# Local attention: score matmuls of two heads alternate between the row halves, units taken two at a time

### Which function is being tuned?

```python
# x: (16, 2048, 1024)
x = x + global_attention(layernorm(x))            # 16 heads, causal
def local_layer(x):                                # applied twice, 8 heads of 64
    q, k, v = split(shift_token(x) @ wqkv)         # to heads
    q, k = rotary_xpos(l2norm(q) * qs, l2norm(k) * ks)
    # windows of 512: queries of window w see keys of windows w-1 and w
    sim = einsum('bhwid,bhwjd->bhwij', q * 8, look_around(k))
    sim = where((i < j) | (i > j + 512) | (j == -1), -max, sim)
    x = x + (softmax(sim) @ look_around(v)) @ wo
    h = layernorm(shift_token(x)) @ w1 + b1        # then a * gelu(g), @ w2
    return x + ...
x = x + local_layers(layernorm(x))
```

### Which lines change?

Both heads of a pair, units u and u+1, are now scored in one go in the steps with even `u`. For each `qt` their matmuls alternate between rows 0 to 63, which go to pA, and rows 64 to 127, which go to pB; the mask matmuls, which read all 128 rows, come in twos behind them. So pA holds the even head and pB the odd one, where they held even and odd `qt`, and both accumulators must have been read before the next `qt` begins. Step `u` (even) is now: the scores of units u and u+1, the turns of u and u+1, the values of u-2; the odd step has the values of u-2 alone. VectorE's loop is changed in the same way. GpSimd's transfer of the maxima additionally waits until the earlier user of the same query tile has read it. The branch for w = 0 (left out below) is changed in the same manner.

```diff
--- before.py
+++ after.py
@@ -694,6 +694,10 @@
         for u in range(16):
             U = 16 * G + u
             po.wait_ge(S["b_mev"], U + 1)
+            if u >= 2:
+                po.wait_ge(S["b_z"], b_z0(G, u - 1))
+            elif G > 0:
+                po.wait_ge(S["b_z"], b_z0(G, 0))
             po.dma_start(out=K.qtlB2[u % 2][64:65, 0:512], in_=K.m4bB2[u % 2]
                          ).then_inc(S["b_m0" if u % 2 == 0 else "b_m1"], 16)
 
@@ -804,56 +808,69 @@
 
 
 def pe_b_scores(pe, K, S, l, w, u):
+
     G = 4 * l + w
     U = 16 * G + u
-    s, h = u // NH_B, u % NH_B
-    ch, r0 = h // 2, 64 * (h % 2)
+    s, ch = u // NH_B, (u % NH_B) // 2
     new = K.kring[w % 2][ch]
     old = K.kring[(w + 1) % 2][ch]
+    c0 = s * 512
     if u == 0:
         pe.wait_ge(S["b_on"], 8 * (G + 1))
     for qt in range(4):
-        pq = K.pA if qt % 2 == 0 else K.pB
-        q = K.qraw[ch][r0:r0 + 64, s * 512 + qt * 128:s * 512 + (qt + 1) * 128]
-        if 4 * U + qt - 1 > 0:
-            pe.wait_ge(S["b_r"], 4 * U + qt - 1)
+        j = 4 * U + 2 * qt
+        qs = slice(c0 + qt * 128, c0 + (qt + 1) * 128)
+        n_old = 512 - qt * 128
+        if j > 1:
+            pe.wait_ge(S["b_r"], j)
         if w > 0:
-            n_old = 512 - qt * 128
             if n_old > 128:
-                pe.matmul(pq[:, 128:n_old], q, old[r0:r0 + 64, s * 512 + qt * 128 + 128:s * 512 + 512],
-                          start=True, stop=True)
+                for r0, pq in ((0, K.pA), (64, K.pB)):
+                    pe.matmul(pq[:, 128:n_old], K.qraw[ch][r0:r0 + 64, qs],
+                              old[r0:r0 + 64, c0 + qt * 128 + 128:c0 + 512], start=True, stop=True)
             if qt > 0:
-                pe.matmul(pq[:, n_old:512], q, new[r0:r0 + 64, s * 512:s * 512 + qt * 128], start=True, stop=True)
-            pe.matmul(pq[:, 0:128], q, old[r0:r0 + 64, s * 512 + qt * 128:s * 512 + qt * 128 + 128],
-                      start=True, stop=False)
-            pe.matmul(pq[:, 0:128], K.identb, K.mcu, start=False, stop=True)
-            pe.matmul(pq[:, 512:640], q, new[r0:r0 + 64, s * 512 + qt * 128:s * 512 + (qt + 1) * 128],
-                      start=True, stop=False)
-            pe.matmul(pq[:, 512:640], K.identb, K.mcl, start=False, stop=True).then_inc(S["b_sc"], 1)
+                for r0, pq in ((0, K.pA), (64, K.pB)):
+                    pe.matmul(pq[:, n_old:512], K.qraw[ch][r0:r0 + 64, qs], new[r0:r0 + 64, c0:c0 + qt * 128],
+                              start=True, stop=True)
+            for r0, pq in ((0, K.pA), (64, K.pB)):
+                pe.matmul(pq[:, 0:128], K.qraw[ch][r0:r0 + 64, qs],
+                          old[r0:r0 + 64, c0 + qt * 128:c0 + qt * 128 + 128], start=True, stop=False)
+            for pq in (K.pA, K.pB):
+                pe.matmul(pq[:, 0:128], K.identb, K.mcu, start=False, stop=True)
+            for r0, pq in ((0, K.pA), (64, K.pB)):
+                pe.matmul(pq[:, 512:640], K.qraw[ch][r0:r0 + 64, qs], new[r0:r0 + 64, qs], start=True, stop=False)
+            for pq in (K.pA, K.pB):
+                pe.matmul(pq[:, 512:640], K.identb, K.mcl, start=False, stop=True).then_inc(S["b_sc"], 1)
...
 def ve_b_maxima(ve, K, S, l, w, u):
     U = 16 * (4 * l + w) + u
     for qt in range(4):
-        pq = K.pA if qt % 2 == 0 else K.pB
-        ve.wait_ge(S["b_sc"], 4 * U + qt + 1)
-        ve.reduce_max(out=K.mstB2[u % 2][:, qt:qt + 1], in_=pq[:, 0:640 if w > 0 else qt * 128 + 128],
-                      axis=AX.X, negate=True).then_inc(S["b_r"], 1)
+        for par in range(2):
+            pq = K.pA if par == 0 else K.pB
+            ve.wait_ge(S["b_sc"], 4 * U + 2 * qt + par + 1)
+            ve.reduce_max(out=K.mstB2[par][:, qt:qt + 1], in_=pq[:, 0:640 if w > 0 else qt * 128 + 128],
+                          axis=AX.X, negate=True).then_inc(S["b_r"], 1)
 
 
 def pe_b_turn(pe, K, S, l, w, u):
     U = 16 * (4 * l + w) + u
-    pe.wait_ge(S["b_r"], 4 * U + 4)
+    pe.wait_ge(S["b_r"], 8 * (U // 2) + 8)
     if U > 0:
         pe.wait_ge(S["b_mev"], U)
-    if U > 1:
-        pe.wait_ge(S["b_be"], U - 1)
+    if U > 3:
+        pe.wait_ge(S["b_be"], U - 2 if u % 2 == 0 else U - 3)
     pe.transpose(K.pFf[0:4, 0:128], K.mstB2[u % 2][:, 0:4], K.identf).then_inc(S["b_t"], 1)
 
 
@@ -905,7 +922,7 @@
     pe.matmul(K.pE[0:65, :], K.zcB[64:65, 0:65], K.ktlB2[0][64:65, 0:512], start=False, stop=True
               ).then_inc(S["b_av"], 1)
     pe.wait_ge(S["b_rc"], U + 1)
-    pe.wait_ge(S["b_mev"], 16 * G + min(u + 2, 16))
+    pe.wait_ge(S["b_mev"], 16 * G + min(u + (4 if u % 2 == 0 else 3), 16))
     pe.matmul(K.pFf[0:64, 0:512], K.ones64[64:65, :], K.rrbB[64:65, :], start=True, stop=True
               ).then_inc(S["b_bc"], 1)
 
@@ -1009,10 +1026,11 @@
         pe_b_qkv(pe, K, S, l, w)
         pe_b_rot(pe, K, S, l, w)
         for u in range(18):
-            if u < 16:
+            if u < 16 and u % 2 == 0:
                 pe_b_scores(pe, K, S, l, w, u)
-            if 1 <= u < 17:
-                pe_b_turn(pe, K, S, l, w, u - 1)
+            if u % 2 == 0 and u < 16:
+                pe_b_turn(pe, K, S, l, w, u)
+                pe_b_turn(pe, K, S, l, w, u + 1)
             if u >= 2:
                 pe_b_values(pe, K, S, l, w, u - 2)
         pe_b_out(pe, K, S, l, w)
...
```

More of the change, by code:

```diff
@@ L833, in pe_b_scores @@
+            for pq in (K.pA, K.pB):
[4 more added lines that the diff above has]
+                pe.matmul(pq[:, 512:640], K.identb, K.mcl, start=False, stop=True).then_inc(S["b_sc"], 1)
         else:
             if qt > 0:
-                pe.matmul(pq[:, 0:qt * 128], q, new[r0:r0 + 64, s * 512:s * 512 + qt * 128], start=True, stop=True)
@@ L836, in pe_b_scores @@
-            pe.matmul(pq[:, qt * 128:(qt + 1) * 128], q,
-                      new[r0:r0 + 64, s * 512 + qt * 128:s * 512 + (qt + 1) * 128], start=True, stop=False)
-            pe.matmul(pq[:, qt * 128:(qt + 1) * 128], K.identb, K.mcl, start=False, stop=True).then_inc(S["b_sc"], 1)
+                for r0, pq in ((0, K.pA), (64, K.pB)):
+                    pe.matmul(pq[:, 0:qt * 128], K.qraw[ch][r0:r0 + 64, qs], new[r0:r0 + 64, c0:c0 + qt * 128],
+                              start=True, stop=True)
@@ L841, in ve_b_maxima @@
+            for r0, pq in ((0, K.pA), (64, K.pB)):
+                pe.matmul(pq[:, qt * 128:(qt + 1) * 128], K.qraw[ch][r0:r0 + 64, qs], new[r0:r0 + 64, qs],
+                          start=True, stop=False)
+            for pq in (K.pA, K.pB):
+                pe.matmul(pq[:, qt * 128:(qt + 1) * 128], K.identb, K.mcl, start=False, stop=True
+                          ).then_inc(S["b_sc"], 1)
 def ve_b_maxima(ve, K, S, l, w, u):
@@ L1027, in ve_b @@
         for u in range(18):
-            if u < 16:
+            if u < 16 and u % 2 == 0:
                 ve_b_maxima(ve, K, S, l, w, u)
-            if 1 <= u < 17:
-                ve_b_turn(ve, K, S, l, w, u - 1)
+            if u % 2 == 0 and u < 16:
+                ve_b_turn(ve, K, S, l, w, u)
+                ve_b_turn(ve, K, S, l, w, u + 1)
             if u >= 2:
```

### What did one profiled run look like?

One profiled execution on the slowest core, in us unless ns is written; L12 is line 12 of the kernel. 1 busy time (PEld: TensorE's weight loads), 2 busy tenths in 40 slices (PEclk: granted clock), 3 DMA queues, 4 the chain that ended last, 5 costly groups with the idle time before them and its releaser, 6 DMA issues.

```text
span 10830.7 us, 88588 instructions; the slowest of 8 cores (10788.8 to 10830.7 us)
## 1 busy us (share of the span) xinstructions
PE 6878.4 (64%) x26848; PEld 2766.8 (26%) x26848; DVE 3542.1 (33%) x6382; ACT 2161.9 (20%) x3892; POOL 229.4 (2%) x420
## 2 busy tenths in 40 slices
PE   0677777477777645565572688574574756288766
PEld 0322222132222212232230233231231312033333
DVE  1443433544434333323334311013333333511122
ACT  0023333102333212222221111001231322111100
POOL 0000000000000000000000000000000000000000
PEclk9865555685555665565655899885656555699877
DMA  7100000400000121010102122431101011122333
GB/s 142 51 6 8 8 8 30 132 31 7 7 7 9 48 93 43 14 55 6 51 8 69 39 47 47 119 112 45 53 8 50 21 37 43 47 47 47 79 136 110
DMA packets 363081, 520.34 MB, mean 48 GB/s; under 512 B 87060, under 2 KB 196756, under 8 KB 357012
## 3 DMA queue, kind: packets, MB, share of 16 engines
q1 hardware_dynamic: 266132, 417.88, 11.9%
q0 software_dynamic: 68608, 60.07, 3.9%
q10 hardware_dynamic: 27904, 36.72, 1.6%
HBM read 350.72 MB, written 178.27 MB: 49 GB/s over the span
## 4 chain that ended last, share of the span: by engine, by line
PE 53%; DVE 14%; DMA 14%; ACT 10%; issue 7%; ACTq 1%; DVEq 0%; SPq 0%; POOL 0%; POOLq 0%
PE pA L1087 5%; PE pB L1087 4%; PE pE L494 4%; DMA hg_d<-hgst 3%; PE pA L1184 3%; ACT ztA L512 3%; PE pC L481 3%; PE pB L1184 3%; PE pE L903 2%; DVE mstA L421 2%; PE pA L334 2%; DMA hgt<-hg_d 2%; PE pA L711 2%; PE pB L711 2%; PE pB L334 2%
## 5 line engine op out<-in xcount | busy, mean ns | idle before, releaser
L1087 PE MATMUL pA<-hlB,w1c 128*128 128x512 bf16 x2816 | 710.1, 410 | 220.9 <-DVE hgst L1124 186.8
L1087 PE MATMUL pB<-hlB,w1c 128*128 128x512 bf16 x2816 | 636.5, 379 | 0.0
L512 ACT ACTIVATE ztA<-pC 128x512 bf16<-128x512 f32 (+1 forms) x640 | 354.8, 554 | 1124.5 <-PE pC L481 729.0
L1184 PE MATMUL pA<-hgt,w2b 128*128 128x512 bf16 x1408 | 341.5, 407 | 347.4 <-DMA hgt<-hg_d 227.6
L530 DVE COPY rbcA<-pFb 64x512 f32<-64x512 f32 x128 | 87.4, 683 | 1340.0 <-PE pFb L500 1340.0
L1087 PEld LDWEIGHTS pA<-hlB,w1c 128*128 128x128 bf16 x2816 | 290.5, 104 | 618.8 <-issue 339.4
L481 PE MATMUL pC<-qtlA,ktlA 65*128 65x512 bf16 (+2 forms) x640 | 322.4, 504 | 198.5 <-ACT ztA L512 198.2
L494 PE MATMUL pE<-ztA,Vg 128*65 128x512 bf16 (+3 forms) x1280 | 438.7, 519 | 0.8
L943 DVE COPY rbcB<-pFb 64x512 f32<-64x512 f32 x128 | 87.4, 683 | 1066.7 <-PE pFb L909 1066.7
L1124 DVE SCALAR_TENSOR_TENSOR hgst<-pA,c_b,g2st 128x512 bf16<-128x512 f32 x176 | 132.1, 750 | 824.2 <-ACT g2st L1104 457.0
L923 ACT ACTIVATE ztB<-pC 128x128 bf16<-128x128 f32 (+1 forms) x448 | 199.1, 444 | 975.4 <-PE pC L893 908.6
(11 more groups left out here) (282 smaller groups left out, 10890.7 us busy)
## 6 DMA issues: line engine op xcount, KB each, us to landing
hg_d<-hgst SPq DMA_DIRECT2D x44, 1024.0 KB, 8.6
hgt<-hg_d SPq DMA_DIRECT2D x16, 2816.0 KB, 15.8
ytB<-yA_d SPq DMA_DIRECT2D x16, 2052.0 KB, 16.6
ytilB<-yB_d SPq DMA_DIRECT2D x16, 2052.0 KB, 8.5
ytil<-yB_d SPq DMA_DIRECT2D x16, 2052.0 KB, 20.5
yB_d<-ynew SPq DMA_DIRECT2D x16, 2048.0 KB, 10.0
wcB<-wbB_q SPq DMA_DIRECT2D x96, 256.0 KB, 2.7
w1c<-w POOLq DMA_DIRECT2D x44, 512.0 KB, 9.0
```

Source lines behind the costliest of these rows:

```text
L512: se.activation(out=K.ztA[kc][:, col0:512], in_=pz[:, col0:512], func=AF.Exp, scale=0.125).then_inc(S["a3_e"], 1)
L1087: mm = pe.matmul(pq[:, half * 512:(half + 1) * 512], K.wcol2[c2 % 2][:, k * 256 + half * 128:k * 256 + half * 128 + 128], K.hlnB[k][:, tt8 ...
L1184: mm = pe.matmul(bk[d % 4], K.w2b[k][:, d * 128:(d + 1) * 128], hgt[:, k * 512:(k + 1) * 512], start=(k == 0), stop=(k == W2C - 1))
```

### How long did it take before?

| | |
|---|---|
| Time, median of 3 runs | 10897.94 us (10859.6 to 11120.3) |
| Profiled execution | 10832.28 us, span of its slowest core 10830.7 us |
| Spans of the 8 cores | 10788.8 to 10830.7 us |
| TensorE busy | 6878.4 us (64%), 26848 matmuls |
| VectorE busy | 3542.1 us (33%) |
| ScalarE busy | 2161.9 us (20%) |
| Mean granted TensorE clock | 0.672 to 0.675 of full speed |
| Chain of waits that ended last | TensorE 53%, VectorE 14%, DMA 14%, ScalarE 10%, issue 7% |

### What was expected?

TensorE's order was taken to set local attention's pace; 221 to 307 us for old-window pairs plus 40 to 55 us for window 0 gave 260 to 360 us more. Expected 11170 us, between 11050 and 11290.

### What happened to the run time?

New time over old: 1.0288, so slower.

| | before | after |
|---|---|---|
| Time, median of 3 runs | 10897.94 us | 11210.93 us (11172.88 to 11277.0) |
| Ratio to before, 95% interval | | 1.0288 (1.018 to 1.0396) |
| Profiled execution, span of its slowest core | 10832.28 us, 10830.7 us | 11172.88 us, 11171.3 us |
| TensorE busy | 6878.4 us | 6839.5 us (61%) |
| VectorE busy | 3542.1 us | 3539.6 us (32%) |

What follows compares the result with a forecast made beforehand.

Steps and rivals of the forecast that it cites:

- The step of 128 queries: Local attention scores: each two-head step chains matmuls, two maxima and the way back, 3.2 to 3.8 us, four times a pair.
- The turns: Directly behind a pair's scores: two transposes of 0.42 us and a copy of 0.27 us with handovers, some 1.2 us.
- The sum per pair: Scores and turns with an old window: 14.4 to 16.2 us against 9.8 for two units, 4.6 to 6.4 us more.
- The sum: Local attention: 48 old-window pairs add 221 to 307 us, 16 window-0 pairs 40 to 55 us; together 260 to 360 us.
- What was said to cost nothing: Local attention: the added wait on transfers of maxima costs nothing; the clock is already at its lower level, 0.50.
- A term that was missing: Values part of local attention: some 10.2 us a unit, claimed unchanged and still behind the scores in TensorE's order.
- The strongest way to another outcome: Scores: halves stream together, paired masks hide loads, matmuls below 1 us a step; loss some 150 us, not 2% slower.

### Why was the prediction right?

**The main cause.** The kernel became slower because, within the scores and behind them, TensorE and VectorE now wait for each other where they worked side by side. TensorE's waits for VectorE in the scores and turns, summed over the whole changed kernel on its slowest core (line waiting and line waited for, us in total, times, longest us):

```profile
PE pA L829 <- DVE mstB L863: 168.7, 96, 2.1
PE pFb L874 <- DVE mstB L863: 118.2, 64, 2.0
PE pA L833 <- DVE mstB L863: 81.7, 48, 1.7
PE pA L847 <- DVE mstB L863: 55.2, 48, 1.6
PE pFb L874 <- DVE m4B L882: 45.7, 64, 1.1
```

The score matmuls (L829, L833, L847) wait 305.6 us and the turns (L874) 163.9 us, 469.5 us in all, where the kernel before had 27.7 us of such waits. What the alternation of the halves saves, 3.2 us of TensorE's busy time in a pair of units, pays for a part of it.

Two things make these waits. One is the lock step: a head's accumulator is not filled while the other is read, so a step of 128 queries is 1.5 us of matmuls, then two maxima of 0.82 us that start 0.74 us apart, then the way back, 3.19 us in all. The other is that the turns follow the scores at once: TensorE waits for the last two maxima (1.92 us), transposes, waits for VectorE's copy (0.71 us), transposes again. With the turns alone moved into the values of an earlier unit, the pair of units went from 35.3 to some 32.1 us and the two local attention stages gave back 177 of 263 us. Undoing alternation and lock step alone gave back 113 us, which is what two opposite terms leave: with the heads' matmuls one after the other, under the same single wait, the stages took 94 us more than with the alternation, and giving each accumulator its own wait then saved 207 us. So the turns are the larger cause if the lock step is charged with what the alternation gains, and the lock step is the larger one by itself. Undoing both gave back 248 us and left the stages 16 us above those of before. The two overlap (177 + 113 is more than 248 by 42 us). That fits the last maxima: those before the turns are waited for longer in the lock step (1.92 us) than without it (1.29 us), and 0.63 us in each of 64 pairs is 40 us.

**The step of 128 queries.** For each step of two heads, matmuls and then both maxima, the prediction gave 3.2 to 3.8 us, the lower figure if the row halves ran together. They did, and it was 3.19 us. The Trainium skill says in "TensorEngine Tiling (Array Packing)", Key Properties, that different tiles can execute weight loads and matmuls in parallel. The trace agrees: matmuls of the lower and the upper 64 rows start at 5127.60 and 5127.61 us in the changed kernel, and with the order changed to head after head TensorE's part of the step took 2.44 us in place of 1.48. The Trainium skill says in "TensorEngine Tiling (Array Packing)", PSUM Bottleneck, that tiling speeds up TensorE but not the evacuation of PSUM, the reading of its results. That is what the step shows: VectorE's two maxima end 1.87 us behind the last score matmul's start, and no gain in the matmuls touches them.

**The turns.** For two transposes and a copy behind the scores the prediction took some 1.2 us, which was a little short: from the start of the first transpose to the first matmul of the values it was 1.52 us, and the wait in front of the first one, 1.92 us, was 0.2 us longer than the wait at the head of a step. From the first score matmul to the first matmul of the values a pair took 14.62 us (5124.28 to 5138.90), within the 14.4 to 16.2 us of the prediction. What that replaces was taken at 9.8 us for two units; with their turns it was 2 x 5.04 = 10.08 us (5014.02 to 5019.06 in the kernel before). So scores and turns cost 4.54 us more, and the values another 0.38 us, which the prediction had at nothing. The sum per pair, 4.6 to 6.4 us more, held at its lower end, 4.92 us, with two small errors in it that cancel: the old way was 0.28 us longer than assumed, and the values did change.

**The sum.** It gave 221 to 307 us for the windows with an old one and 40 to 55 us for window 0. Measured by the pairs they are 48 x 4.92 = 236 us and 16 x 2.95 = 47 us, and 263 us by the stages themselves (270 us with the second layer measured). The time expected, 11170 us, stands for 272 us more than the 10897.94 us of before, at the low end of the 260 to 360 us of its own sum, and that is what the stages show. The medians of the kernel differ by 313 us. The 41 us between 11170 and the measured 11210.93 us are no evidence either way: two executions of the changed kernel, 11172.88 and 11210.93 us, differ by 38 us, and on the profiled core some 70 us come from the feedforward at a lower clock, which no term of the prediction speaks of.

**What was said to cost nothing.** The prediction had the added wait on the transfers of maxima cost nothing. That fits: no matmul of the values stands behind such a transfer in the list of waits of the changed kernel, and the kernel that keeps the wait and the pairs but undoes lock step, alternation and bare turns stands at 0.9944 of before (0.9872 to 1.0017). It had the clock stay at its lower level in this stage: right, 0.50 in the pairs of both kernels.

**A term that was missing.** The prediction said that the values are not changed. They took 20.70 us of a pair in place of 20.32 us. ScalarE's three copies for the next even head now stand directly before the exponentials of the odd head. Timeline of the changed kernel, the first matmuls of the values of an even unit and of the odd one behind it:

```profile
5103.59 0.26 PE L909 MATMUL pC<-qtlB,ktlB 65*128 65x128 bf16 x1
...
5104.05 0.28 ACT L940 ACTIVATE ztB<-pC 128x128 bf16<-128x128 f32 x1 [15.94 <-PE pC L910]
...
5104.64 0.31 PE L909 MATMUL pC<-qtlB,ktlB 65*128 65x128 bf16 x1
...
5113.70 0.29 PE L909 MATMUL pC<-qtlB,ktlB 65*128 65x128 bf16 x1
...
5114.00 0.61 ACT L985 ACTIVATE qtlB<-qrB 64x512 bf16<-64x512 bf16 x1
...
5114.64 0.28 ACT L940 ACTIVATE ztB<-pC 128x128 bf16<-128x128 f32 x1
...
5115.22 0.31 PE L909 MATMUL pC<-qtlB,ktlB 65*128 65x128 bf16 x1
```

In the even unit the next matmul of this line into pC starts 1.05 us after the first, in the odd one 1.52 us, because the last copy holds the first exponential until 5114.64. These 0.47 us are of the size of what the kernel with both causes undone has left over (30.70 us a pair against 30.40). That it is the copies was read from the trace and not tried.

**The strongest way to another outcome** had the matmuls of a step fall below 1 us, if the halves streamed together and the paired masks hid their loads. The halves did stream together, but a step has three changes between 64-row and 128-row matmuls that still stand one behind another, and the part was 1.48 us. The 150 us of loss that went with it did not come about. (The prediction wrote 11030 us for it; 10898 + 150 is 11048 us. Nothing else hangs on that figure.)

### What carries over to other kernels?

Packing two small matmuls side by side can cost more than it saves when it uses up the buffers that let two engines overlap. Here it took 3.2 us of TensorE's work from each pair and spent both accumulators on it, one of which TensorE had filled while VectorE read the other. With the waits alike the packing saved 94 us, and a wait for each accumulator, which alternating between the two rules out, was worth 207 us with the heads one after the other. Before such a change, draw one step with both engines and count the buffers that are left for overlap: if every buffer is written in one go and read in one go, the step is the sum of both engines, not the larger of them.

And keep the short answers, such as a transpose of results that have just been reduced, away from the end of the work that makes them: directly behind the scores the same two instructions held a pair for 3.44 us. In the middle of another unit's work the first held TensorE for 0.30 us (5160.21 to 5160.51), the second fell into a wait for ScalarE that was there anyway, and the pair became 3.3 us shorter.

### What did the runs show of the hardware?

Two matmuls of 64 rows by 384 columns, one on rows 0 to 63 and one on rows 64 to 127 with different accumulators, start 0.01 us apart and last 0.48 and 0.50 us, where one alone took 0.50 us in the kernel before; their weight loads also stand side by side. Timeline of the changed kernel with the weight loads (PEld):

```profile
5039.34 0.48 PE L829 MATMUL pA<-kgB,qrB 64*128 64x384 bf16 x1 [0.87 <-DVE vgB L807]
5039.34 0.10 PEld L829 LDWEIGHTS pB<-kgB,qrB 64*128 64x128 bf16 x1
5039.35 0.10 PEld L836 LDWEIGHTS pA<-kgB,qrB 64*128 64x128 bf16 x1
5039.35 0.50 PE L829 MATMUL pB<-kgB,qrB 64*128 64x384 bf16 x1
...
5039.88 0.29 PE L839 MATMUL pA<-c_mcu,c_identb 128*128 128x128 bf16 x1
5039.97 0.31 PE L839 MATMUL pB<-c_mcu,c_identb 128*128 128x128 bf16 x1
5040.21 0.29 PE L841 MATMUL pA<-kgB,qrB 64*128 64x128 bf16 x1
5040.22 0.28 PE L841 MATMUL pB<-kgB,qrB 64*128 64x128 bf16 x1
5040.43 0.29 PE L843 MATMUL pA<-c_mcl,c_identb 128*128 128x128 bf16 x1
```

A change between 64-row and 128-row matmuls costs. Two 128-row matmuls of 128 columns (L839) start 0.09 us apart, but the 64-row ones behind them (L841) only 0.24 us after the second, and from L841 to the 128-row L843 it is 0.21 us again. The weight load of L841 is recorded at 5040.21, with its matmul, where that of the second L839 starts at 5039.90, 0.07 us ahead of it. In the kernel that went head after head, where every one of these matmuls is such a change, they stand 0.22 us apart (5234.01, 5234.23 and 5234.45 us). It is not the change of inputs by itself: in the values, matmuls of 65 rows and the 128-row masks behind them start 0.11 us apart (5103.86 and 5103.97 us). The Trainium skill has this in "TensorEngine Tiling (Array Packing)", Key Properties, as "Changing tiling mode (not just tile) drains the TensorE"; it gives no price, and these rows put it at about 0.11 to 0.15 us a change at 1.2 GHz.
